# The copies of the second maxima move ahead of the transposing DMA on SP, and ahead of two exponentials on ACT

**Trace summary.** The page is one execution under the profiler, slowest core; times in us unless marked ns, Lnnn a source line. Parts: engine busy times, 40 slices in busy tenths (PEclk is TensorE's granted clock), DMA queues, the critical chain, the costliest instruction groups (busy, mean ns, idle before and its releaser), DMA issues.

```text
span 330.1 us, 11843 instructions
## 1 busy us (share of the span) xinstructions
PE 294.4 (89%) x3574; PEld 229.5 (70%) x3574; DVE 211.4 (64%) x599; ACT 232.5 (70%) x613; POOL 211.1 (64%) x524
## 2 busy tenths in 40 slices
PE   5999459989798899999999989988789999999996
PEld 3465226766575676667667667655579999999996
DVE  6761975767576687877768768878637635344441
ACT  4331355888687899889989989866675666757572
POOL 6442275888777898999999989987563422232212
PEclk9999987999899999999999999999999999999999
DMA  2982312764735455464564956643112332313232
GB/s 78 297 189 56 64 38 39 120 96 85 120 63 110 85 104 109 81 134 85 105 108 84 109 116 91 124 86 77 20 30 42 68 59 48 71 37 70 42 66 54
DMA packets 88244, 28.57 MB, mean 87 GB/s; under 512 B 70048, under 2 KB 87891, under 8 KB 88212
## 3 DMA queue, kind: packets, MB, share of 16 engines
q1 hardware_dynamic: 88212, 28.17, 45.1%
HBM read 8.73 MB, written 2.40 MB: 34 GB/s over the span
## 4 chain that ended last, share of the span: by engine, by line
PE 50%; SPq 17%; DMA 10%; POOL 8%; issue 7%; DVE 4%; ACT 4%; POOLq 0%; ACTq 0%; DVEq 0%
PE bank L1343 12%; SPq L296 7%; SPq L286 7%; DMA qkT<-mT 6%; PE bank L1195 4%; DMA qkT<-stack 4%; PE bank L1326 3%; PE bank L1329 3%; PE bank L1328 3%; PE bank L1327 3%; PE bank L1176 3%; POOL stack L439 2%; PE bank L1115 2%; PE bank L1149 2%; PE bank L1137 2%
## 5 line engine op out<-in xcount | busy, mean ns | idle before, releaser
L860 DVE TENSOR_REDUCE mx<-bank 128x4 f32<-128x512 f32 x128 | 82.3, 683 | 30.3 <-PE bank L1149 29.9
L448 POOL TENSOR_SCALAR_AFFINE_SELECT P<-P 128x512 f32<-128x512 f32 x128 | 78.4, 638 | 19.8 <-ACT P L637 19.2
L637 ACT ACTIVATE P<-bank 128x512 f32<-128x512 f32 x128 | 70.0, 604 | 20.3 <-PE bank L1176 19.8
L734 ACT ACTIVATE hT<-bank,b1c 128x256 f32<-128x256 f32 (+1 forms) x80 | 36.5, 474 | 27.5 <-PE bank L1329 27.5
L1343 PE MATMUL bank<-w,hT 128*128 128x144 f32 (+1 forms) x320 | 41.9, 286 | 0.0
L1343 PEld LDWEIGHTS bank<-w,hT 128*128 128x128 f32 (+1 forms) x320 | 40.2, 190 | 0.0
L611 ACT CAST stack<-bank 128x432 bf16<-128x432 f32 x64 | 30.2, 525 | 13.7 <-PE bank L1121 13.2
L832 DVE SCALAR_TENSOR_TENSOR zl<-bank,scaleT,zh 128x128 fp32r<-128x128 f32 x64 | 22.4, 350 | 26.9 <-ACT zrest L588 26.7
L410 POOL COPY tn<-tn 128x32 f32<-128x32 f32 x64 | 14.1, 223 | 36.8 <-DVE tn L823 29.6
L1176 PE MATMUL bank<-qkT 56*128 56x128 bf16 x512 | 26.1, 223 | 12.7 <-DMA qkT<-mT 10.9
L1195 PE MATMUL bank<-P,vx 128*20 128x128 f32 (+1 forms) x1024 | 35.3, 279 | 0.0
(11 more groups left out here) (158 smaller groups left out, 701.9 us busy)
## 6 DMA issues: line engine op xcount, KB each, us to landing
bcg<-gates SPq DMA_DIRECT2D x64, 72.0 KB, 2.9
out<-xr SPq DMA_DIRECT2D x15, 144.0 KB, 2.8
qkT<-mT SPq DMA_DIRECT2D x128, 2.0 KB
xr<-in_x SPq DMA_DIRECT2D x1, 1152.0 KB, 7.0
xr<-in_x SPq DMA_DIRECT2D x1, 576.0 KB, 4.8
w<-in_L_cond_W SPq DMA_DIRECT2D x2, 288.0 KB
qkT<-stack SPq DMA_TRANSPOSE x32, 4.3
xr<-in_x SPq DMA_DIRECT2D x1, 432.0 KB, 3.6
```

The source lines that it names most:

```text
L448: g.affine_select(out=part, in_=part, compare_op=ALU.is_ge, fill=0.0, base=0, pattern=[[0, HH // 2], [1, 128]], channel_multiplier=-1).the ...
L637: a.activation(P[p][h][:, n * HH // 2:(n + 1) * HH // 2, :], bank[ST_BANK[n]][:, :].rearrange("p (h t) -> p h t", t=128), ACT.Exp, scale=S ...
L734: a.activation(hT[q][0:n, c, :], bank[h_bank(j)[c]][0:n, 0:256], ACT.Silu, bias=b1c[0:n, c:c + 1]).then_inc(s["silu_done"], 1)
L860: v.tensor_reduce(mx[:, h, n * HH // 2:(n + 1) * HH // 2], bank[k][:, :].rearrange("p (h t) -> p h t", t=128), AX.X, ALU.max)\
```

**Timings so far.**

- median of 3 runs: 328.95 us
- the profiled execution's own time: 331.77 us
- its span: 330.1 us
- mean granted TensorE clock: 0.984
- PE, DVE, ACT, POOL busy: 294.4, 211.4, 232.5, 211.1 us
- PE busy from 120 to 155 us (granted clock 1.00): 33.08 of 35 us
- start of the transposing DMAs' issue, from 121.38 to 191.88 us: 12 steps of 5.88 us
- issue of one transposing DMA, median of 32: 1.885 us
- issue of one maxima DMA, median of 128: 0.631 us

**Reference program.**

```python
mod = jax.nn.silu(c) @ Wa + ba
sh_msa, sc_msa, g_msa, sh_mlp, sc_mlp, g_mlp = jnp.split(mod, 6, axis=1)
x = x + g_msa[:, None, :] * _attn(_modulate(_ln(x), sh_msa, sc_msa), Wq, Wk, Wv, Wp, bp)
x = x + g_mlp[:, None, :] * _mlp(_modulate(_ln(x), sh_mlp, sc_mlp), W1, b1, W2, b2)
...
# _attn
q = (x @ Wq).reshape(b, t, H, HD).transpose(0, 2, 1, 3)
...
scores = jnp.einsum('bhqd,bhkd->bhqk', q, k) / np.sqrt(HD)
mask = jnp.triu(jnp.ones((t, t), bool), k=1)
scores = jnp.where(mask, -jnp.inf, scores)
w = jax.nn.softmax(scores, axis=-1)
ctx = jnp.einsum('bhqk,bhkd->bhqd', w, v).transpose(0, 2, 1, 3).reshape(b, t, d)
return ctx @ Wp + bp
```

**Change tried.** Two calls change places in the list of SP: in step u the copies of the maxima of sequence u-1, half 1, are issued ahead of the transposing DMA of u+1, not behind it. On ACT the copy of these maxima from PSUM to `mT` goes ahead of the two exponentials of u-2, half 1, not behind them. No work is added or taken away.

```diff
             def step(i, u, behind, more):
+                if has(-1, behind, more):
+                    place_maxima(*later(i, u, -1), 1)
                 if has(1, behind, more):
                     turn(*later(i, u, 1))
-                if has(-1, behind, more):
-                    place_maxima(*later(i, u, -1), 1)
                 if has(-2, behind, more):
                     load_gate(*later(i, u, -2))
...
             def step(i, u, behind, more):
                 if has(3, behind, more):
                     normalize1(*later(i, u, 3))
+                if has(-1, behind, more):
+                    evacuate_mT(*later(i, u, -1), 1)
                 if has(-2, behind, more):
                     exponentials(*later(i, u, -2), 1, 0)
                     exponentials(*later(i, u, -2), 1, 1)
...
                     evacuate_back(*later(i, u, -3))
-                if has(-1, behind, more):
-                    evacuate_mT(*later(i, u, -1), 1)
                 if has(2, behind, more):
                     evacuate_high(*later(i, u, 2))
```

**Forecast.** The prediction took PE and SP's queue as nearly full in the attention loop, about 28 steps of 5.9 us. An estimated 0.1 us a step stays, 2.8 us in all, with MLP and start about unchanged: 331.5 us, range 322.5 to 338 us.

**After the run.** Change in run time: +2.5%.

The changed kernel takes 335.6 us (median of 4 runs, 335.38 to 339.7) against 328.59 us before (4 runs, 327.26 to 329.01): 1.025 times as long, 95% interval 1.017 to 1.033, or 7.0 us more. The profiled execution took 335.64 us; its mean granted TensorE clock was 0.954, against 0.984 before. Other runs of the changed kernel had clocks of 0.969 and 0.985 and took 335.4 to 339.7 us, so the lower clock of that one isn't the loss. The profiled execution of the kernel before (331.77 us) is none of its 4 runs and took some 3 us more than their median.

A forecast was written before the change was run, and what follows sets the result against it.

The forecast's parts named there:

- The gain: Attention loop, PE ahead of the scores by key: second maxima land some 2.3 us earlier, so a 0.25 us wait goes.
- The loss: Attention loop, SP's queue: transposing DMA starts 1.1 us later; PE's 0.6 us slack becomes a wait of about 0.7 us.
- What stays: Attention loop: a step is first 0.45 us longer, part is absorbed, an estimated 0.1 us stays, 2.8 us over 28 steps.
- SP's own sum stays: SP's queue in the attention loop: no issue is removed, so the sum of SP's issue times was to stay.
- ACT's copy fits into its idle time: ACT ahead of the exponentials: the 0.24 us copy fits into 0.32 us of idling, so the exponentials hardly move.
- The strongest way to the other side: Attention loop: PE's lag settles, PE keeps 0.25 us a step, 7 us, giving 322 us; faster by over 0.5%: chance 0.33.

**Why the prediction was right, and what it mis-sized.**

The main cause of the 7.0 us: the transposing DMA is issued behind two more small copies, which take 0.63 us each to issue, and it had only about 0.6 us to spare. PE's wait for it rose from 1.6 to 19.6 us, more than the 10.0 us that its wait for the maxima fell. Two kernels with the same number of copies showed that the place counts: with one more small copy ahead of the transposing DMA the time was 344.73 us, with it behind 332.39 us (both without the attention's gate loads). A second cause adds to it in the middle of the loop, where SP's queue is full: the gate load became dearer to issue. Its share of the 7.0 us isn't settled.

- **Slower, 331.5 us, in a range of 322.5 to 338 us.** Right in direction, and 335.6 us lies in the range. The increase was sized at 2.8 us by its sum and came to 7.0 us. The direction had been given a chance of 0.45 and the range is 15.5 us wide, so the hit says little for the sum.
- **The gain: 0.25 us a step of waiting for the second maxima goes.** Right in mechanism, somewhat small in size: 10.9 us of waiting became 0.9 us, 10.0 / 28 = 0.36 us for each of some 28 steps. The 0.25 us was read from a single step.
- **The loss: a slack of 0.6 us becomes a wait of about 0.7 us.** Right: 18.0 us more waiting is 18.0 / 28 = 0.64 us a step. In the step read from the trace, issue at 155.24 and use at 159.57 us lie 4.33 us apart, the landing time of 4.3 us.
- **What stays: 0.1 us a step, because the rest is absorbed.** This is the step that failed in size. Steps in the middle of the loop went from 5.89 to 6.18 us, 0.29 us each, and the end by 7.0 us, 7.0 / 28 = 0.25 us a step. The absorption was a guess, and there was little to absorb into: in the kernel before, SP waited for the stack 0.9 us in all from 100 to 190 us, and PE's waits other than the two above came to 1.7 us in all from 85 to 225 us. One place to work it out was the way that the change newly makes: transposing DMA, scores on PE, ACT's list with the copy of the second maxima, the issue of the copies, and the second next transposing DMA. After the change it took 12.47 us for two steps, 6.23 us a step, beside steps of 6.18 us. The other was SP's own list.
- **SP's own sum stays, as no issue is removed.** This step failed too. The gate load, now right behind the transposing DMA, took 0.93 us to issue and not 0.35 us, and SP waited only 1.6 of 90 us in both kernels, so its sum went from 5.89 to 6.18 us a step with the steps themselves. It isn't the whole cause. With the gate loads left out in both kernels, the changed one was at 335.05 and the other at 328.42 us, a gap of 6.6 us where 7.0 us was measured with them, though SP then idled 15.3 us in 90 us. But in the middle of the loop the change adds 0.29 us a step with the gate loads (5.89 to 6.18 us) and 0.15 us without (5.80 to 5.95 us), and without them 5.7 of the 6.6 us are lost before that stretch. Why they are lost there, and so how much of the 7.0 us is the gate load's, stays open.
- **ACT's copy fits into its idle time.** Right: with the copy moved on ACT and SP's order as before the kernel took 327.04 us, ratio 0.999 (0.993 to 1.005). With SP's order changed and ACT's as before it took 346.21 us in its one run, 10.6 us above the full change; the copy that SP waits for then stands behind two exponentials. Steps in the middle of the loop were 0.25 us longer for it; 10.2 us of the difference were there before them, and that run's granted clock from 60 to 100 us was 0.83, against 1.00 in the full change.
- **The strongest way to the other side, 322 us with PE keeping the whole gain.** It asked that a late transposing DMA cost nothing in the long run. One more small copy ahead of it cost 12.3 us against the same copy behind it.

The Trainium skill, "DMA: Bandwidth & Descriptors", section "Issuing engines are not separate DMA queues", says that starting DMAs from several engines saves only the sequencer's issue time, which is usually small beside the transfer. Here it isn't small: the median issue of a transposing DMA is 1.885 us of 4.3 us to landing, and four copies at 0.631 us each add 2.5 us to a step of 5.9 us. No run here issued these copies from another engine.

**What to carry to other kernels.**

In an engine's list of DMA issues, ask of each entry how long it takes to land and how much its user can spare, and put the one with the least to spare first; here moving 1.26 us of small issues ahead of a DMA with 0.6 us to spare cost most or all of 7.0 us, though the small ones were waited for more (10.9 us) than it was (1.6 us). When an order changes in a loop, look for the way that it newly closes over several steps, and divide its length by the number of steps before guessing how much will be absorbed. Where the issuing engine hardly waits, add up its list as well, with the new neighbours: here that sum grew by 0.29 us a step though no issue was added. If one half of a change seems only to repair the other half, run them apart.

**What the runs showed of the hardware.**

The time that SP needs to issue a DMA went with what was issued just ahead. In the middle of the loop a gate load of 72 KB took 0.34 to 0.36 us behind the maxima copies and 0.74 to 1.15 us right behind a transposing DMA; a transposing DMA took 1.5 to 2.0 us behind small copies, and 2.65 to 3.02 us right behind a gate load. Near both ends of the loop some took as long behind small copies as well (2.95 us at 203.87 us in the kernel before, 3.03 us at 61.47 us in the changed one), so the neighbour isn't all; what makes an issue dear is not shown. The pair was dearer with the gate load ahead, 0.34 + 2.91 us, than behind, 1.86 + 0.93 us, and that kernel took 355.32 us, 19.7 us more than with the gate load behind. So a sum of issue times taken from one order needn't hold for another.
